# A ternary feed-forward block on one core: operands laid out by the host, gathered diagonal rows, paced loads, three hidden buffers, a new order

**Trace summary.** How to read it: one execution, slowest core, us unless ns; L and a number is a source line. 1 busy time by engine, 2 the same in 40 slices (tenths; PEclk the granted TensorE clock), 3 DMA queues, 4 the chain that set the end, 5 groups by cost and what they waited for, 6 DMA issues and landing times.

```text
span 68.9 us, 978 instructions
## 1 busy us (share of the span) xinstructions
PE 44.3 (64%) x270; PEld 26.8 (39%) x270; DVE 52.7 (76%) x107; ACT 47.0 (68%) x72; POOL 46.5 (68%) x78
## 2 busy tenths in 40 slices
PE   0300230989466999669646967989999520998940
PEld 0200220657356885123514352243635400656620
DVE  0200602739899879999999999999999999998830
ACT  5206150879999999889996798999994897060000
POOL 5677688675276675789988769999698399800000
PEclk9999999999996589999999999999999999559999
DMA  0499999999100000000000007434272096902222
GB/s 0 85 369 363 351 297 326 421 366 342 47 0 0 0 0 0 10 0 5 0 5 0 0 0 152 93 65 97 55 141 88 27 131 120 261 4 76 75 77 76
DMA packets 11705, 7.79 MB, mean 113 GB/s; under 512 B 6836, under 2 KB 11316, under 8 KB 11700
## 3 DMA queue, kind: packets, MB, share of 16 engines
q1 hardware_dynamic: 11444, 7.60, 39.1%
q0 software_dynamic: 256, 0.13, 0.7%
HBM read 5.11 MB, written 1.05 MB: 89 GB/s over the span
## 4 chain that ended last, share of the span: by engine, by line
DVE 31%; PE 19%; DMA 16%; issue 13%; ACT 11%; POOL 4%; DVEq 0%; POOLq 0%
DMA cw_rows<-in_L_cond_weights,row_idx 9%; DVE hid L573 8%; PE y_ps L847 8%; ACT w_int L376 6%; DVE h_peak L582 5%; DMA hr_t<-hr 5%; PE t_ps L767 4%; DVE xg L539 3%; DVE x_peak L544 3%; ACT abs_values L371 3%; DVE w_t L526 3%; PE y_ps L790 2%; DMA cond_i<-in_itok_B 2%; POOL h_root L313 2%; PE y_ps L747 2%
## 5 line engine op out<-in xcount | busy, mean ns | idle before, releaser
L322 POOL TENSOR_TENSOR hg<-hid,g_all 128x1024 f32<-128x1024 f32 x7 | 16.5, 2364 | 2.5 <-ACT hr L427 1.8
L427 ACT ACTIVATE hr<-hg,h_scale 128x1024 int16<-128x1024 f32 x7 | 8.0, 1147 | 4.1 <-DVE h_scale L596 4.1
L573 DVE SCALAR_TENSOR_TENSOR hid<-v_ps,x_deq,gate 128x1024 f32<-128x1024 f32 x8 | 10.2, 1278 | 0.0
L242 POOL DMA_INDIRECT cw_rows<-in_L_cond_weights,row_idx x8 | 7.9, 984 | 3.0 <-issue 2.2
L847 PE MATMUL y_ps<-w_t,hr_t 128*128 128x256 f16 x64 | 9.8, 305 | 0.0
L582 DVE TENSOR_REDUCE h_peak<-hg 128x1 f32<-128x1024 f32 x8 | 9.6, 1204 | 0.0
L798 PE MATMUL a_ps<-w_t,xq_t 128*128 128x512 bf16 x32 | 8.2, 380 | 1.6 <-DVE xq_t L562 0.9
L798 PE MATMUL v_ps<-w_t,xq_t 128*128 128x512 bf16 x32 | 8.3, 381 | 1.1 <-DVE hid L573 0.9
L411 ACT ACTIVATE gate<-a_ps,x_deq 128x1024 f32<-128x1024 f32 x8 | 8.8, 1106 | 0.1
L419 ACT ACTIVATE h_sq_junk<-hid 128x1024 bf16<-128x1024 f32 x8 | 8.4, 1045 | 0.6 <-DVE hid L573 0.6
L376 ACT ACTIVATE w_int<-w_sb,inv_mean 128x2048 int16<-128x2048 f32 x3 | 6.0, 1995 | 2.8 <-DVE inv_mean L504 2.8
(11 more groups left out here) (87 smaller groups left out, 91.5 us busy)
## 6 DMA issues: line engine op xcount, KB each, us to landing
w_sb<-in_L_ffn_w SPq DMA_DIRECT2D x6, 512.0 KB, 6.7
x_sb<-in_x SPq DMA_DIRECT2D x4, 256.0 KB, 8.7
out<-x_sb SPq DMA_DIRECT2D x8, 128.0 KB, 1.8
g_all<-in_L_ffn_g SPq DMA_DIRECT2D x1, 512.0 KB, 10.4
g<-in_L_ffn_g SPq DMA_DIRECT2D x2, 128.0 KB, 7.4
cw_rows<-in_L_cond_weights,row_idx POOLq DMA_INDIRECT x8, 5.8
hr_t<-hr SPq DMA_TRANSPOSE x6, 3.1
cond_i<-in_itok_B SPq DMA_DIRECT2D x1, 0.1 KB
```

Of the source, the lines that this page charges most:

```text
L242: pool.indirect_dma_start(cw_rows[:, t, :], None, cond_rows, bass.IndirectOffsetOnAxis(ap=row_idx[:, t:t + 1].bitcast(UINT32), axis=0)).th ...
L322: pool.tensor_tensor(hg[:, t % 2], hid[:, t % 2], g3_all[:], ALU.mult).then_inc(hg_ready, 1)
L427: act.activation(hr[:, t % 2], hg[:, t % 2], ACT.Copy, scale=h_scale[:, r:r + 1], bias=LIFT).then_inc(hr_ready, 1)
L573: dve.scalar_tensor_tensor(hid[:, t % 2], v_ps[:], x_deq[:, t // 2, 1, t % 2:t % 2 + 1], gate[:, t % 2], ALU.mult, ALU.mult).then_inc(hid_ ...
```

**Timings so far.**

| what | value |
|---|---|
| median time of 3 runs (lowest, highest) | 72.16 us (71.7, 72.17) |
| span of the profiled execution | 68.9 us |
| VectorE (DVE) busy | 52.7 us (76%), 107 instructions |
| ScalarE (ACT) busy | 47.0 us (68%), 72 instructions |
| GpSimd (POOL) busy | 46.5 us (68%), 78 instructions |
| TensorE (PE) busy | 44.3 us (64%), 270 instructions |
| chain that ended last | DVE 31%, PE 19%, DMA 16%, issue 13%, ACT 11%, POOL 4% |
| read from memory, written | 5.11 MB, 1.05 MB |

**Task.**

```python
def _rmsnorm(x, g):
    return g * (x * rsqrt(mean(x * x, axis=-1, keepdims=True) + 1e-8))
def _act_quant(x):
    scale = 127.0 / clip(max(abs(x), axis=-1, keepdims=True), 0.0001, None)
    return clip(round(x * scale), -128, 127) / scale
def _ternary_quant(w):
    s = mean(abs(w))
    return round(tanh(w / (s + 1e-8))) * arctanh(s)
def _linear_bit(x, w, g):
    return einsum('bsd,od->bso', _act_quant(_rmsnorm(x, g)), _ternary_quant(w))
# x (32, 32, 256); conditions (32,); weights (200, 32, 32); w1, w2 (1024, 256); w3 (256, 1024); all f32
xc = einsum('bct,bcd->bdt', x, weights[conditions])
h = silu(_linear_bit(xc, w1, g1)) * _linear_bit(xc, w2, g2)
return x + _linear_bit(h, w3, g3)
```

**Change tried.** The host hands over w1, w2 and w3 transposed, x by pairs, the condition indices repeated for each partition, and each condition matrix four times on the diagonal of padded rows of 128 columns, so that a gather writes the matmul's operand (128 rows of 512 bytes for a tile). The transposes of the weights and their copies out of PSUM are gone; VectorE converts the rounded weights in SBUF. ScalarE's queue issues the loads of w1; the loads after the first x wait until two, then four gathers have been issued. The inverse root of the mean square is one power per value instead of two (root and inverse root), and dequantizing factors move from VectorE to GpSimd. The rounding of x moves from GpSimd and ScalarE to VectorE. Hidden tiles have three buffers, ScalarE copies the last two turned tiles, and the order of every engine's list is new. In the diff below a line of "..." also stands for removed lines; the functions before are shown above.

```diff
...
+BUFS = 3
...
+        w_sb = [sb("w1_sb", [P, KD, HID]), sb("w2_sb", [P, KD, HID]), sb("w3_sb", [P, KH, FEAT])]
+        cond_i = sb("cond_i", [P, TILES], INT32)
+        g12_all = sb("g12_all", [P, 2, FEAT])
...
+            def load_w(m, c):
+                dst, src = w_half(m, c)
+                sp.dma_start(dst, src).then_inc(w_in[m][c], 16)
...
+            sp.dma_start(cond_i[:], cond).then_inc(cond_in, 16)
+            load_x(0)
+            sp.wait_ge(gathers_begun, 1)
+            sp.dma_start(g12_all[:], g12.partition_broadcast(P)).then_inc(g12_in, 16)
             load_w(1, 0)
...
+            load_x(1)
             load_w(1, 1)
...
+            sp.wait_ge(gathers_begun, 2)
             load_w(2, 0)
+            load_x(2)
             load_w(2, 1)
...
             load_x(3)
...
+            sp.dma_start(g3_all[:], g3.partition_broadcast(P)).then_inc(g3_in, 16)
             turn(0)
             turn(1)
             turn(2)
             turn(3)
+            turn(4)
             store(0)
             store(1)
...
             turn(5)
...
             def gather(t):
                 if t == 0:
                     pool.wait_ge(idx_ready, 1)
...
+                pool.indirect_dma_start(cw_diag[:, t, :], None, cond_w,
                                         bass.IndirectOffsetOnAxis(ap=row_idx[:, t:t + 1].bitcast(UINT32), axis=0)
                                         ).then_inc(cw_in[t // 2], 16)
...
+                pool.wait_ge(power_made, 1)
+                pool.tensor_tensor(x_root[:, p], x_base[:, p], minus_half[:], ALU.pow).then_inc(xroot_ready, 1)
             def x_deq_of(p):
+                pool.wait_ge(xpeak_ready, p + 1)
+                pool.wait_ge(xroot_ready, p + 1)
+                pool.tensor_tensor(x_deq0[:, p], x_peak[:, p], x_root[:, p].unsqueeze(1).to_broadcast([P, 2, 2]), ALU.mult).then_inc(xdeq0_ready, 1)
                 pool.wait_ge(xdeq0_ready, p + 1)
                 pool.wait_ge(atanh_ready, 1)
...
+                for k in range(2):
+                    pool.tensor_scalar(x_deq[:, p, k], x_deq0[:, p, k], 1.0, atanh[:, k:k + 1], ALU.max, ALU.mult).then_inc(xdeq_ready, 1)
...
+            def root(t):
+                pool.wait_ge(hss_ready, t + 1)
+                pool.tensor_tensor(h_root[:, t:t + 1], h_ss[:, t:t + 1], minus_half[:, 0:1], ALU.pow).then_inc(hroot_ready, 1)
+            def deq(t):
+                pool.wait_ge(hpeak_ready, t + 1)
+                pool.wait_ge(hroot_ready, t + 1)
+                pool.tensor_scalar(h_deq0[:, t:t + 1], h_peak[:, t:t + 1], h_root[:, t:t + 1], 1.0, ALU.mult, ALU.max).then_inc(hdeq0_ready, 1)
+                pool.wait_ge(hdeq0_ready, t + 1)
+                pool.tensor_scalar(h_deq[:, t:t + 1], h_deq0[:, t:t + 1], atanh[:, 2:3], None, ALU.mult).then_inc(hdeq_ready, 1)
...
             gather(0)
             gather(1)
+            pool.memset(minus_one[:, 0:1], -1.0).then_inc(gathers_begun, 1)
             gather(2)
+            gather(3)
+            pool.memset(minus_one[:, 1:3], -1.0).then_inc(gathers_begun, 1)
+            gather(4)
             make_ident()
...
             gather(5)
+            pool.memset(halves[:, 0:2], 0.5 * FLOOR / QMAX).then_inc(halves_made, 1)
+            pool.memset(halves[:, 2:3], 0.5 * FLOOR / QMAX / UNIT).then_inc(halves_made, 1)
+            for b in range(BUFS):
+                pool.memset(hid[:, b, HID:HID + 1], (EPS * HID) ** 0.5).then_inc(eps_made, 1)
+            x_root_of(0)
             gather(6)
             gather(7)
...
+            pool.memset(ones16[:], 1.0).then_inc(lift_made, 1)
+            pool.memset(tiny[:], TINY).then_inc(lift_made, 1)
+            x_root_of(1)
...
+            def load_w(m, c):
+                dst, src = w_half(m, c)
+                act.dma_start(dst, src).then_inc(w_in[m][c], 16)
+            def abs_half(m, c):
+                act.wait_ge(w_in[m][c], 16)
+                i = 2 * m + c
+                act.activation(abs_values[:, i], w_half(m, c)[0] if m < 2 else w_half(m, c)[0].rearrange("p j d -> p (j d)"), ACT.Abs,
+                               accum_out=abs_sum[:, i:i + 1]).then_inc(abs_a, 1)
+            def tanh(m, c):
                 act.wait_ge(inv_ready, m + 1)
...
+                if m < 2:
+                    o, i = w_int[m][:, c, :], w_sb[m][:, c, :]
+                else:
+                    o, i = w_int[m][:, 4 * c:4 * c + 4, :], w_sb[m][:, 4 * c:4 * c + 4, :]
+                act.activation(o, i, ACT.Tanh, scale=inv_mean[:, m:m + 1]).then_inc(w_rounded, 1)
...
             def x_squares(p):
...
+                for i in (1, 0) if p == 0 else (0, 1):
+                    act.wait_ge(xc_ready, 2)
+                    if p > 0 or i == 0:
+                        act.wait_ge(xg_ready, 2 * p + i + 1)
+                    act.activation(x_sq_junk[:, 2 * p + i], xc_ps[p][i], ACT.Square, scale=FLOOR / FEAT ** 0.5,
                                    accum_out=x_ss[:, p, i:i + 1]).then_inc(xss_ready, 1)
...
+            def keep_h(t):
+                act.wait_ge(y_ready, t - TURNED + 1)
+                act.wait_ge(ht_ready, t - BY_DMA + 1)
+                act.activation(hr_t[:, t % TURNED], ht_ps[t % 2].bitcast(INT16).rearrange("p (j n) -> p j n", j=KH), ACT.Copy).then_inc(hq_ready, 1)
+            load_w(0, 0)
+            load_w(0, 1)
+            nc.scalar.preload_act_table_set("silu_and_others")
+            abs_half(0, 0)
             x_squares(0)
...
+            abs_half(1, 0)
+            tanh(0, 0)
+            tanh(0, 1)
+            abs_half(2, 0)
             x_squares(1)
...
+            abs_half(2, 1)
+            tanh(1, 0)
+            x_squares(2)
             logarithm()
...
+            tanh(1, 1)
             x_squares(3)
             silu(0)
...
+            tanh(2, 0)
             silu(1)
...
+            squares(0)
+            tanh(2, 1)
             silu(2)
...
             squares(1)
...
+            dve.tensor_scalar(row_idx[:], cond_i[:], float(P), part_f[:], ALU.mult, ALU.add).then_inc(idx_ready, 1)
...
+            def convert(m, c):
+                dve.wait_ge(w_rounded, 2 * m + c + 1)
+                s = slice(c, c + 1) if m < 2 else slice(4 * c, 4 * c + 4)
+                dve.tensor_copy(w_t[m][:, s, :], w_int[m][:, s, :]).then_inc(wq_ready, 1)
...
+            def x_gain(p, i):
+                dve.wait_ge(xc_ready, 2 * p + i + 1)
+                if p == 0 and i == 0:
+                    dve.wait_ge(g12_in, 16)
+                if p == 0 and i == 1:
+                    dve.wait_ge(xss_ready, 1)
+                dve.tensor_tensor(xg[:, p, :, i], xc_ps[p][i].unsqueeze(1).to_broadcast([P, 2, FEAT]), g12_all[:], ALU.mult).then_inc(xg_ready, 1)
...
+            def x_scale_of(p):
+                dve.wait_ge(xinv_ready, p + 1)
                 dve.wait_ge(xroot_ready, p + 1)
...
+                for i in range(2):
+                    dve.tensor_scalar(x_scale[:, p, :, i], x_inv[:, p, :, i], x_root[:, p, i:i + 1], QMAX, ALU.min, ALU.mult).then_inc(xscale_ready, 1)
+            def x_round(p, k):
+                dve.wait_ge(xscale_ready, 2 * (p + 1))
+                for i in range(2):
+                    dve.tensor_scalar(xr[:, p, k, i], xg[:, p, k, i], x_scale[:, p, k, i:i + 1], ROUNDER, ALU.mult, ALU.add).then_inc(xr_ready, 1)
...
+            def peak(t):
                 if t < TILES - 1:
                     dve.wait_ge(hg_ready, t + 1)
                 else:
                     dve.wait_ge(hg_last, 1)
+                dve.tensor_reduce(h_peak[:, t:t + 1], hg[:, t % BUFS], AX.X, ALU.max, apply_absolute_value=True).then_inc(hpeak_ready, 1)
+            def scale(t):
                 dve.wait_ge(hpeak_ready, t + 1)
+                dve.reciprocal(h_inv[:, t:t + 1], h_peak[:, t:t + 1]).then_inc(hinv_ready, 1)
+                dve.wait_ge(hinv_ready, t + 1)
                 dve.wait_ge(hroot_ready, t + 1)
...
+            abs_half(0, 1)
+            x_gain(0, 0)
+            x_gain(0, 1)
+            inverse(0)
+            x_peak_of(0)
+            abs_half(1, 1)
             mean(0)
+            x_scale_of(0)
+            convert(0, 0)
+            x_round(0, 0)
+            x_gain(1, 0)
+            x_gain(1, 1)
+            inverse(1)
+            x_peak_of(1)
+            inverse(2)
             mean(1)
             mean(2)
+            x_round(0, 1)
             arctanh_start()
+            convert(0, 1)
+            x_scale_of(1)
+            x_gain(2, 0)
+            x_round(1, 0)
+            x_gain(2, 1)
+            x_round(1, 1)
+            convert(1, 0)
             x_keep(0)
+            x_peak_of(2)
+            x_gain(3, 0)
+            convert(1, 1)
+            x_scale_of(2)
+            x_gain(3, 1)
+            x_round(2, 0)
+            hidden(0)
             x_keep(1)
+            x_peak_of(3)
             hidden(1)
+            peak(0)
+            scale(0)
+            x_scale_of(3)
+            x_round(2, 1)
             hidden(2)
...
             def condition(p):
...
```

(196 more changed lines are left out.)

422 lines of the change are left out of this document (85 added, 337 removed).

**Outcome.** Change in run time: +9.1%.

| what | before | after |
|---|---|---|
| median time | 72.16 us | 78.65 us (78.13 to 79.36, 4 runs) |
| ratio, 95% interval | 1 | 1.0913 [1.0828, 1.0997] |
| span of the profiled execution | 68.9 us | 77.1 us |
| VectorE busy | 52.7 us | 56.3 us |
| ScalarE, GpSimd, TensorE busy | 47.0, 46.5, 44.3 us | 45.1, 46.1, 45.2 us |

The kernel became slower by 9%. Of the 8.2 us of span, 4.5 are there at the first product and 3.6 more come between it and the last residual (41.0 us instead of 37.4); the tail behind it is the same 2.1 us.

What follows compares the result with a forecast made beforehand. The prediction took the chain of waits to the first product, then a full VectorE, as the bound; nothing or 1 us at the start and about 2.6 us after, some lost in the tail, gave 72.16 - 3.2 = 69.0 us, range 66.2 to 71.8.

Steps and rivals of the forecast that it cites:

- the start: Up to the first gated product: condition rows at 7.5 us, first tanh about 1 us earlier, first product at 28.5 to 30.
- The full stage: From the first product to the tail, VectorE full and setting the pace: about 2.6 us less work for it.
- fewer waits: In the stage where VectorE is full: fewer waits through the third buffer of hidden tiles, given no size.
- the queue behind the logarithm: ScalarE before the first gate: logarithm and squares of pair 3, chained behind VectorE's gains, could delay that gate 2 us more.
- its way to slower: First gate held up 2 us more by logarithm and squares; with late last transfers 73.2 us; slower by over 1%: 0.13.
- The forecast's other way to slower: In the tail: later down-projections delay the transfers of the last tiles; with the late first gate, 73.2 us.

**Why the prediction was wrong.**

The forecast was 69.0 us, faster; the kernel took 78.65 us.

**Main cause.** About half of the loss is that VectorE's roundings of x, the scale of a pair and the casts of w3, all from SBUF to SBUF, now stood right behind the products, and a product is what releases GpSimd's gain of 2.36 us. Those operations ended only when the gain had ended: a rounding took 2435 ns instead of 342, a cast 2484 instead of 418, two scales 1.54 us instead of 0.35, 5.3 us in all. With the gain cut to 64 of its 1024 columns they were short and the kernel took 72.97 us, 1.027 times the kernel before on the same chip; with nothing changed but their place in VectorE's list, ahead of the second product, it took 74.27 us, 1.043 times the kernel before instead of 1.091. The other half lies in the start, below: with that order the first product still came 4.8 us later than before, at 34.23 us.

The measured pattern is that of the Trainium skill, page "SBUF — State Buffer", section "Who interferes with whom": VectorE and GpSimd share one pair of SBUF ports, a VectorE operation in a two-port mode and a GpSimd operation exclude each other for the whole instruction, and the second "fully blocks". The trace agrees: the blocked rounding started at 43.80 us, 0.1 us after the gain, and ended at 46.24, the gain at 46.08.

**The full stage, forecast as 2.6 us shorter because VectorE had that much less work.** The step that failed is the price of what was moved onto VectorE. A rounding of 256 columns was put at 0.25 us, scaled from one of 1024 columns that took 745 ns where no gain ran (undisturbed it was 0.34), and no price was set for what GpSimd does at that moment. The kernel before had done these roundings on GpSimd and ScalarE, and read its weights from PSUM, where a gain does not block VectorE: with VectorE's list reordered a copy of 1024 columns out of PSUM took 0.69 us in the middle of a gain. The saving itself was real but smaller: with the stalls out of the way the stage took 36.4 us against 37.4 before, 1.0 us and not 2.6. VectorE's work in it did fall, from 35.9 to 32.5 us busy (0.5 us of that had moved ahead of the stage), but VectorE then idled 3.9 us instead of 1.5, where the forecast had counted on fewer waits.

**The start, forecast with the first tanh about 1 us earlier and the first product at 28.5 to 30 us.** The first product came at 33.93 us against 29.42. Two steps failed. The rows did land earlier (the first condition matmul started at 8.86 us; 7.5 was assumed), but the loads held back for them came late: the first gain of x had to wait for g1 and g2, which the pacing had sent at 7.42 us and which landed at about 12.3, and VectorE then idled 0.93 us for half of w2, sent at 8.74 us and landed at 16.07. The first gain of x still came 2.9 us earlier than before, but the first tanh, now chained behind it, came at 14.53 us instead of 12.27. Pacing less is no cure: with no pacing the rows came for a matmul at 12.60 us, and with only g1, g2 and w2 ahead of the wait at 11.23, and the first product stayed at 34.12 us. The other step is the queue behind the logarithm, which the forecast named as its way to slower and priced at 2 us: with ScalarE's list reordered the first product came 1.6 us earlier and the kernel took 76.97 us, 1.076 times the kernel before. The mechanism was right, but it was held as a risk and not put into the sum.

**What stays open.** With both lists reordered the kernel still takes 1.031 times the time before, and whether the two savings add is not decided. The first product then comes at 33.33 us, 3.9 us later than before. The trace shows why this may be so, and no run tested it: from 12.5 to 33.3 us VectorE is busy for 17.4 us, against 14.6 from 12.0 to 29.4 before, and twelve roundings of x, 3.6 us, are new in that list.

**The forecast's other way to slower** was late transfers of the last tiles. That did not happen: the span behind the last residual is 2.1 us in both.

**ScalarE is not free to take the work back in any order.** With three roundings and the casts of w3 moved to it, VectorE lost 5.9 us of busy time and the kernel still took 78.67 us, 1.116 times the kernel before, because ScalarE's list then held the gates back by up to 2.77 us each.

**What to carry to other kernels.**

Price an operation by what the other engines do at the moment it will run, not only by its duration elsewhere: when work from SBUF to SBUF moves onto VectorE, look in the trace for the GpSimd operation that its predecessor releases. A long maximum beside a short median in one group of equal shapes is the sign, and moving the operation a few places in its own engine's list is the cheapest test. When loads are paced, put everything that the first consumer needs on one list with its landing time; the earliest operand decides nothing.

**What the runs showed of the hardware that was not expected.**

- Not every VectorE operation waits for the gain. Under a running gain a scale of 128x1 took 0.21 us, a reciprocal of 128x4 0.18 us, a reduction of 1024 columns 1.21 us and a copy out of PSUM 0.69 us, as elsewhere; a scale of only 128x2 took 1.40 us, and 1.93 us with ScalarE's list reordered, instead of 0.22. The Trainium skill's page "VectorE: DVE Perf Modes", section "Mode 2×_2P — use both read ports for one tensor", asks for a single source in SBUF and an outermost non-unit dimension that is even, or odd and equal in source and destination. Whether that parts 128x2 from 128x1 is not shown: no run here varied it alone.
- A VectorE product of two SBUF tensors waits as well. In the kernel before, the gain that VectorE does itself for the last tile took 2056 ns; it started at 56.44 us under a gain that ran from 55.05 to 57.41. In the kernel after no gain ran beside it, and it took 1216 ns. The kernel before:

```profile
55.05 2.36 POOL L322 TENSOR_TENSOR hg<-hid,g_all 128x1024 f32<-128x1024 f32 x1 [1.11 <-ACT hr L427]
...
56.44 2.06 DVE L621 TENSOR_TENSOR hg<-hid,g_all 128x1024 f32<-128x1024 f32 x1
```

- It works the other way round too. A GpSimd scale of 128x1, 0.29 us elsewhere, took 1.06 us beside that operation in the kernel after (67.40 to 68.62 us):

```profile
67.40 1.22 DVE L553 TENSOR_TENSOR hg<-hid,g_all 128x1024 f32<-128x1024 f32 x1
...
67.73 1.06 POOL L283 TENSOR_SCALAR h_deq<-h_peak,h_root 128x1 f32<-128x1 f32 x1
```

- The granted clock of TensorE was 0.57, for the most part the lower level of 1.2 GHz, from 34 to 38 and from 44 to 52 us, where it was 1.00 from 30 to 50 us before. TensorE had idled 1.40 us for a gate just before the first stretch and idled 2.54 us for the copy of pair 2 inside the second, and in them four matmuls of 512 columns took 1.80 to 1.91 us instead of 1.04. With VectorE's list reordered the clock was still 0.70 from 33.9 to 44 us; what it costs in all was not tried.
